# LayerNorm affine on ScalarE, the mask in eight bf16 matmul tiles, one rotary instruction, fewer waits, and a new order of calls

**Trace summary.** How to read it: one execution, slowest core, us unless ns; L and a number is a source line. 1 busy time by engine, 2 the same in 40 slices (tenths; PEclk the granted TensorE clock), 3 DMA queues, 4 the chain that set the end, 5 groups by cost and what they waited for, 6 DMA issues and landing times.

```text
span 487.0 us, 19888 instructions; the slowest of 8 cores (470.8 to 487.0 us)
## 1 busy us (share of the span) xinstructions
PE 437.0 (90%) x8230; PEld 358.1 (74%) x8230; DVE 388.4 (80%) x859; ACT 339.1 (70%) x607; POOL 322.1 (66%) x204
## 2 busy tenths in 40 slices
PE   4375899989999989999979999999999999999972
PEld 4154688868878877878858888878888878887862
DVE  3668778977898988898966898997898989894434
ACT  2343568757877778787774878787787867867645
POOL 3867687694796695696783796796697758554100
PEclk9967989999999999999997999999999999999998
DMA  7714133243244254134352143234223212311200
GB/s 133 181 39 106 41 100 79 70 110 85 59 113 98 58 101 101 46 90 104 64 89 69 52 114 102 58 98 111 57 68 101 56 42 72 79 35 39 66 1 22
DMA packets 32328, 37.84 MB, mean 78 GB/s; under 512 B 5232, under 2 KB 23024, under 8 KB 32240
## 3 DMA queue, kind: packets, MB, share of 16 engines
q1 hardware_dynamic: 32240, 36.58, 31.5%
HBM read 18.21 MB, written 0.26 MB: 38 GB/s over the span
## 4 chain that ended last, share of the span: by engine, by line
PE 82%; issue 7%; DVE 4%; ACT 4%; DMA 2%; POOL 2%; SPq 1%; ACTq 0%; DVEq 0%; POOLq 0%
PE ring L1082 44%; PE pj L1082 14%; PE sc L1082 10%; PE ring L1115 8%; PE ring L1154 5%; DMA qsc_sb<-qsc_dram 2%; PE ring L1225 1%; DVE norm_v L827 1%; ACT sq L575 1%; ACT qT L580 1%; ACT kT L580 1%; SPq L340 1%; DVE t L325 1%; POOL t L496 0%; POOL t L505 0%
## 5 line engine op out<-in xcount | busy, mean ns | idle before, releaser
L505 POOL TENSOR_TENSOR t<-t,norm_r 128x1024 f32<-128x1024 f32 x48 | 90.5, 1906 | 106.1 <-DVE norm_r L798 106.1
L496 POOL TENSOR_TENSOR t<-t 128x1024 f32<-128x1024 f32 x48 | 112.6, 2367 | 3.6 <-DVE t L325 3.6
L815 DVE TENSOR_TENSOR t<-pj,rot 128x512 f32<-128x512 f32 x96 | 66.1, 688 | 21.6 <-ACT sq L575 16.5
L575 ACT ACTIVATE sq<-pj 128x512 f32<-128x512 f32 x96 | 57.4, 598 | 33.1 <-PE pj L1082 32.7
L1082 PEld LDWEIGHTS ring<-pT,v 64*64 64x64 f32 x2304 | 53.6, 137 | 18.6 <-issue 16.4
L1082 PE MATMUL ring<-pT,v 64*64 64x32 f32 x2304 | 62.2, 225 | 3.7 <-issue 3.7
L325 DVE TENSOR_TENSOR t<-pj,rot 128x512 f32<-128x512 f32 x96 | 65.3, 680 | 0.0
L1082 PE MATMUL pj<-w_hi,xs_hi 128*128 128x512 f32 x96 | 46.9, 489 | 17.1 <-DVE xs_lo L955 13.2
L827 DVE TENSOR_REDUCE norm_v<-sq 128x32 f32<-128x2048 f32 x24 | 54.6, 2276 | 0.0
L515 POOL TENSOR_TENSOR pn<-e,den 128x1024 f32<-128x1024 f32 x24 | 45.8, 1908 | 13.0 <-DVE den L891 13.0
L1082 PE MATMUL ring<-pT,v_sb 64*64 64x32 f32 x768 | 52.0, 222 | 0.0
(11 more groups left out here) (119 smaller groups left out, 957.7 us busy)
## 6 DMA issues: line engine op xcount, KB each, us to landing
v<-v_sb SPq DMA_DIRECT2D x96, 128.0 KB, 2.4
wst<-wqkv_dram SPq DMA_DIRECT2D x66, 128.0 KB, 3.0
v<-v_sb SPq DMA_DIRECT2D x84, 64.0 KB, 2.0
wo_sb<-wo_dram SPq DMA_DIRECT2D x24, 128.0 KB, 3.0
wf_sb<-wf_dram SPq DMA_DIRECT2D x18, 134.5 KB, 2.5
wf_sb<-wf_dram SPq DMA_DIRECT2D x6, 134.0 KB, 3.4
qsc_sb<-qsc_dram SPq DMA_DIRECT2D x6, 128.0 KB, 6.1
v<-wqkv_dram SPq DMA_DIRECT2D x6, 128.0 KB, 4.9
```

What stands on the lines that cost most here:

```text
L496: nc.gpsimd.tensor_tensor(v, v, t2[:, g, :], ALU.add).then_inc(joined.sem, 1)
L505: nc.gpsimd.tensor_tensor(v, v, norm_r[:, n % NORMS, g * H:g * H + H].unsqueeze(2).to_broadcast([P, H, D]), ALU.mult).then_inc(normed.sem, 1)
L575: nc.scalar.activation(sq[:, c // 2, h:h + 512], pj[c % 2][:], ACT.Square).then_inc(squared.sem, 1)
L815: nc.vector.tensor_tensor(t1[:, n % 2, g, h:h + 512].rearrange("p (h d) -> p h d", h=heads), bank[:].rearrange("p (h d) -> p h d", h=heads ...
```

**Starting point.**

- time, median of 2 runs: 489.34 us (486.73 to 491.95)
- the profiled execution's own time: 488.82 us
- its span, slowest core (others from 470.8): 487.0 us
- granted TensorE clock, mean of that core: 0.965
- TensorE busy: 437.0 us, 90%
- VectorE busy: 388.4 us, 80%
- ScalarE busy: 339.1 us, 70%
- GpSimd busy: 322.1 us, 66%
- TensorE busy from 60 to 420 us: 348.1 of 360 us

**Task.**

```
xn = layernorm(x)                                   # x: (8, 512, 128)
s  = causal_attention(xn) @ out_w + out_b           # one head of 128, small
y  = xn
for i in range(6):                                  # DEPTH
    t = shift_tokens(y)                             # second half of the channels from the token before
    q, k, v = split(t @ Wqkv[i])                    # 16 heads of 64
    q, k = l2norm(q) * q_scale[i], l2norm(k) * k_scale[i]
    q, k = rotary(q, scale), rotary(k, 1 / scale)   # v * cos + rotate_half(v) * sin
    sim = 8 * q k^T  in windows of 32 tokens, each with the window before it, masked
    y = softmax(sim) v @ Wo[i] + y                  # residual: y, not t
    u = layernorm(shift_tokens(y)) * g[i] + b[i]
    a, gate = split(u @ W1[i] + b1[i])              # 2 x 341
    y = (a * gelu(gate)) @ W2[i] + b2[i] + y
out = x + s * silu(y)
```

**Change tried.**

- The LayerNorm affine goes from VectorE (`tensor_scalar`) to ScalarE (`activation` Identity with scale and bias), behind the copies of the probabilities and ahead of the Gelu.
- The mask, two bf16 matmuls of 128 x 128 weights by 512 columns, becomes eight of 64 rows by 32 columns of weights, by 512 columns.
- The two rotary products of a 512-column piece become one instruction with two outputs; the turn of the halves goes from that product's input to the read of GpSimd's sum.
- Waits that an earlier wait covers are taken out; score waits are by halves.
- The calls of TensorE, VectorE and SyncE are ordered anew, and the ring's banks with them.

```diff
-                for c in range(0, HD, 512):
-                    mm(sc[:, c:c + 512], eye_b[:], mask_sb[:, 0 if n % NT == 0 else 1, :], True, False)
+                for w in range(WPT):
+                    for half in range(2):
+                        r, c = slice(D * half, D * half + D), D * half + (W if w else 0)
+                        mm(sc[W * w:W * w + W, 512 * half:512 * half + 512], eye_b[r, c:c + W],
+                           mask_sb[r, 0 if n % NT == 0 else 1, :], True, False)
...
-                nc.vector.tensor_tensor(t1[:, n % 2, g, h:h + 512].rearrange("p (h d) -> p h d", h=heads),
-                                               bank[:].rearrange("p (h d) -> p h d", h=heads),
-                                               tab[:, 0].unsqueeze(1).to_broadcast([P, heads, D]), ALU.mult)
-                turned_product(nc.vector, n, g, h, bank[:]).then_inc(roped.sem, 1)
+                bank, heads = pj[c % 2], 512 // D
+                both = [P, 2, heads, D]
+                nc.vector.tensor_tensor(t12[:, n % 2:3:2 - n % 2, g, h:h + 512].rearrange("p k (h d) -> p k h d", h=heads),
+                                        bank[:].rearrange("p (h d) -> p h d", h=heads).unsqueeze(1).to_broadcast(both),
+                                        rot[:, n // NT % 2, :, n % NT, g, :].unsqueeze(2).to_broadcast(both),
+                                        ALU.mult).then_inc(roped.sem, 1)
...
+            def affine(n):
+                act.wait_ge(xhat_ready.sem, xhat_ready.of(n, 1))
+                if n % NT == 0:
+                    act.wait_ge(s_wf[n // NT % 2], 16 * WF_PIECES * (n // NT // 2 + 1))
+                if n:
+                    act.wait_ge(ring_filled, max(filled((kind, n - 1, 0)) for kind in ("GATE", "VALUE")))
+                nc.scalar.activation(la[:], bank_of(("SPREAD", n, 0))[:, 0:P], ACT.Identity, bias=vec_of(n, 2 * NCH + 2),
+                                     scale=vec_of(n, 2 * NCH + 1)).then_inc(affine_ready.sem, 1)
...
                 probabilities_out(s - 2, 1)
+                affine(s - 3)
                 gelu(s - 3, 0)
...
-                pe.wait_ge(pT_ready.sem, pT_ready.of(n, i // 2 + 1))
-                for r in range(2):
-                    pe.wait_ge(s_v2[r], 16 * v2_dmas(n))
+                if i % 2 == 0:
+                    pe.wait_ge(pT_ready.sem, pT_ready.of(n, i // 2 + 1))
+                if i == 0:
+                    for r in range(2):
+                        pe.wait_ge(s_v2[r], 16 * v2_dmas(n))
...
```

More of the change, by code:

```diff
@@ L57 @@
 CAUSAL = STEPS - 1
-DRAIN = 7
-SLOTS = range(-5, STEPS + DRAIN)
+DRAIN = 6
+SLOTS = range(-3, STEPS + DRAIN)
 WCH = 4
@@ L82 @@
 BANKS = 4
-BANK = {"Q": (0, 2,),
+BANK = {"Q": (1, 2,),
         "K": (0, 1,),
-        "PT": (0, 2,),
-        "V": (1, 3,),
+        "PT": (0, 1,),
+        "V": (1, 2,),
         "GATE": (1,),
@@ L89 @@
         "OUT": (2,),
-        "U": (0, 3,),
-        "A_QKV": (2,),
+        "U": (3, 0,),
+        "A_QKV": (3,),
         "A_SCORES": (3,),
[L93 to L96, removed]
+        "A_PT": (1,),
+        "A_MIX": (0,),
+        "A_OUT": (1,),
+        "MEAN": (0,),
         "VAR": (2,),
-        "SPREAD": (1,),
+        "SPREAD": (2,),
         "ATTN": (1,)}
@@ L102 @@
 for s in SLOTS:
-    JOBS += [("Q", s - 2, 1),
+    JOBS += [("V", s - 3, 1),
+             ("A_QKV", s - 1, 0),
+             ("MEAN", s - 4, 0),
+             ("Q", s - 2, 0),
+             ("Q", s - 2, 1),
              ("K", s - 2, 0),
+             ("A_PT", s - 2, 0),
+             ("A_SCORES", s - 1, 0),
              ("K", s - 2, 1),
-             ("A_OUT", s - 4, 0),
              ("VAR", s - 4, 0),
-             ("A_SCORES", s - 1, 0),
              ("A_MIX", s - 2, 0),
+             ("PT", s - 3, 0),
              ("SPREAD", s - 4, 0),
-             ("PT", s - 3, 0),
              ("PT", s - 3, 1),
              ("GATE", s - 4, 0),
+             ("VALUE", s - 4, 0),
              ("U", s - 3, 0),
              ("U", s - 3, 1),
-             ("VALUE", s - 4, 0),
              ("V", s - 2, 0),
+             ("A_OUT", s - 3, 0),
              ("OUT", s - 4, 0),
[L119 to L124, removed]
+             ("ATTN", s - 3, 0)]
 JOBS = [job for job in JOBS if (causal if job[0].startswith("A_") else valid)(job[1])]
@@ L181, in build @@
         xs_hi, xs_lo = sb("xs_hi", [P, NT, P], F32R), sb("xs_lo", [P, NT, P], F32R)
-        sq, t1, t2 = sb("sq", [P, 2, HD]), sb("t1", [P, 2, 2, HD]), sb("t2", [P, 2, HD])
+        sq, t12 = sb("sq", [P, 2, HD]), sb("t12", [P, 3, 2, HD])
+        t1, t2 = t12[:, 0:2], t12[:, 2]
         norm_r = sb("norm_r", [P, NORMS, 2 * H])
@@ L432, in _ @@
             for s in SLOTS:
[L433 to L438, removed]
+                duplicate_values(s + 2, 1)
+                load_pieces(s + 2, 2)
+                load_pieces(s + 2, 3)
+                duplicate_values(s + 2, 0)
+                load_pieces(s + 3, 0)
+                load_pieces(s + 3, 1)
             for t in range(NT):
@@ L494, in join @@
                 pool.wait_ge(roped.sem, roped.of(n, 2 * g + 2))
-                v = t1[:, n % 2, g, :]
-                nc.gpsimd.tensor_tensor(v, v, t2[:, g, :], ALU.add).then_inc(joined.sem, 1)
+                v = t1[:, n % 2, g, :].rearrange("p (h s d) -> p h s d", h=H, s=2)
+                turned = t2[:, g, :].rearrange("p (h s d) -> p h s d", h=H, s=2)[:, :, ::-1, :]
+                nc.gpsimd.tensor_tensor(v, v, turned, ALU.add).then_inc(joined.sem, 1)
             def normalise(n, g):
@@ L500, in normalise @@
                     return
-                pool.wait_ge(norms_made.sem, norms_made.of(n, CHAIN))
                 pool.wait_ge(joined.sem, joined.of(n, g + 1))
+                if g == 0:
+                    pool.wait_ge(norms_made.sem, norms_made.of(n, CHAIN))
                 v = t1[:, n % 2, g, :].rearrange("p (h d) -> p h d", h=H)
@@ L588, in queries @@
                 job = ("Q", n, j)
-                if n:
+                act.wait_ge(ring_filled, filled(job))
+                if n and j == 0:
                     act.wait_ge(scored.sem, scored.of(n - 1, 1))
-                evacuate(job, qT[:, 4 * j:4 * j + 4, :], quad(job), q_ready)
+                nc.scalar.activation(qT[:, 4 * j:4 * j + 4, :], quad(job), ACT.Copy).then_inc(q_ready.sem, 1)
             def keys(n, j):
@@ L597, in keys @@
                 job, c = ("K", n, j), W + P * (n % NT)
-                if n:
+                act.wait_ge(ring_filled, filled(job))
+                if n and j == 0:
                     act.wait_ge(scored.sem, scored.of(n - 1, 1))
-                evacuate(job, kT[:, 4 * j:4 * j + 4, c:c + P], quad(job), k_ready)
+                nc.scalar.activation(kT[:, 4 * j:4 * j + 4, c:c + P], quad(job), ACT.Copy).then_inc(k_ready.sem, 1)
             def probabilities_out(n, j):
@@ L606, in probabilities_out @@
                 job = ("PT", n, j)
-                if n:
+                act.wait_ge(ring_filled, filled(job))
+                if n and j == 0:
                     act.wait_ge(valued.sem, valued.of(n - 1, 2))
-                evacuate(job, pT[:, 4 * j:4 * j + 4, :], quad(job), pT_ready)
+                nc.scalar.activation(pT[:, 4 * j:4 * j + 4, :], quad(job), ACT.Copy).then_inc(pT_ready.sem, 1)
             def values_copy(n, j):
@@ L619, in values_copy @@
                     act.wait_ge(valued.sem, valued.of(n - 2, 2))
-                evacuate(job, v_sb[:, n % 2, 512 * j:512 * j + 512], bank_of(job)[:], v_ready)
+                nc.scalar.activation(v_sb[:, n % 2, 512 * j:512 * j + 512], bank_of(job)[:], ACT.Copy).then_inc(v_ready.sem, 1)
             def values_out(n, j):
@@ L637, in exponentials @@
                 nc.scalar.activation(e[:], e[:], ACT.Exp).then_inc(exp_made.sem, 1)
+            def affine(n):
+                if not valid(n):
+                    return
+                act.wait_ge(xhat_ready.sem, xhat_ready.of(n, 1))
[5 more added lines that the diff above has]
+                                     scale=vec_of(n, 2 * NCH + 1)).then_inc(affine_ready.sem, 1)
             def gelu(n, j):
@@ L643, in gelu @@
                 if j == 0:
-                    act.wait_ge(s_wf[n // NT % 2], 16 * WF_PIECES * (n // NT // 2 + 1))
                     act.wait_ge(ring_filled, filled(("GATE", n, 0)))
+                    if n % NT == 0:
+                        act.wait_ge(s_wf[n // NT % 2], 16 * WF_PIECES * (n // NT // 2 + 1))
                     if n:
@@ L683, in centred_squares @@
                     return
+                act.wait_ge(centred.sem, centred.of(n, 1))
                 if n:
                     act.wait_ge(ring_filled, filled(("VAR", n - 1, 0)))
-                act.wait_ge(centred.sem, centred.of(n, 1))
                 nc.scalar.activation(lq[:], lc[:], ACT.Square).then_inc(lsq_ready.sem, 1)
@@ L805, in rope @@
                 g, h = c // 2, 512 * (c % 2)
+                dve.wait_ge(squared.sem, squared.of(n, c + 1))
                 if c == 0:
```

(120 more changed lines are left out.)

15 lines of the change are left out of this document (removed).

**Outcome.** New time over old: 1.1669, so slower.

| | before | after |
|---|---|---|
| time, median | 489.49 us (10 runs, 480.94 to 498.37) | 565.23 us (12 runs, 562.23 to 568.91) |
| ratio to before | | 1.1669 (95%: 1.1598 to 1.174), slower |
| VectorE busy, profiled core | 388.4 us | 460.0 us |
| TensorE busy | 437.0 us | 438.7 us |
| mean granted TensorE clock of that core | 0.965 | 0.920 |

The kernel is 76 us, or 3.2 us per step, slower by the medians, and about 81 us by the ratio. Some executions show a lower granted clock on the cores of one die and take longer; medians count all runs and ratios leave these out, so a ratio is not always the quotient of the two medians. The page of the kernel after: the span, busy times, shares of the chain of waits, and the rotary product.

A forecast was written before the change was run, and what follows sets the result against it. TensorE was taken to bound the kernel, at 82% of the chain of waits. Mask -7, covered waits -7, GATE wait +12 and layer-output wait +2 us summed to 0: 489 us, range 473 to 503.

The forecast's parts named there:

- VectorE's part of the change: VectorE loses the affine and some rotary-pair time; counted as nothing because TensorE does not wait for VectorE.
- maximum and subtraction coming closer to the layer's output: Last score quarter moves behind half of the values, closing in on the layer output: 0.1 us per step, 2 us added.
- the 0.4 us per step that it set as the most: Full wait at the layer's output in the strongest slower case, beside 0.75 us per step ahead of GATE; 509 us.
- The wait ahead of GATE: TensorE stalls for the affine, on ScalarE behind the second probabilities copy: 0.5 us per step taken, 12 us added.
- the upper bound that was given: TensorE's stall ahead of GATE was put at up to 0.75 us per step.
- The mask: On TensorE's queue, eight tiles side by side cost some 0.3 us instead of 0.59: 0.3 us per step, 7 us saved.
- The rotary pair: On VectorE, some of 2 x 0.69 us per pair saved; counted as nothing, since TensorE does not wait for it.
- Waits already covered by an earlier one: About a dozen covered waits per step leave TensorE's queue: 0.3 us per step, 7 us saved.

**Why the prediction was wrong.**

The forecast was 489 us, no change, with a range of 473 to 503 us; the kernel took 565.23 us.

- **The main cause, missed outright.** The prediction put VectorE's part of the change at nothing because TensorE did not wait for it, and never asked where the reordered instructions would fall beside GpSimd's. The norm chain is nine short VectorE instructions that make the inverse norms of q and k. The new order puts the norm chain right behind the sums of squares, where GpSimd adds the rotary products and splits weights, and lets GpSimd's normalisation start before VectorE makes the low part of the next input. Three VectorE instructions that took 0.22, 0.18 and 0.29 us took 1.45, 1.48 and 1.45 us: 88.6 us more over 24 steps. With the chain moved early in the old kernel and nothing else changed it took 563.14 us, ratio 1.1512 (1.143 to 1.1595), though there the third instruction took only 0.46 us and the three 52 us more; with the placement alone undone in the new kernel it took 517.75 us. That the three are long because of GpSimd and not by their place as such is shown: with GpSimd's sums cut to 64 of 1024 columns two of the three fell to 0.37 and 0.18 us where they stood, and with GpSimd's normalisation held back the third fell to 0.29 us. The old trace held the sign: one of its 24 first steps of the chain met a GpSimd sum and took 1.40 us, where the median was 0.17. How the lost time divides is shown less firmly. The ratio fell from 1.1669 to 1.0968 with the sums cut and to 1.1327 with the normalisation held back, 0.070 and 0.034, against 0.108 with the chain put back, each uncertain by about 0.01. That points to the waits for GpSimd as nearly all of what the placement costs the new kernel, but with the sums cut GpSimd also has 96 us less to do, and no run has the chain ahead of the maxima and the gated values with all waits for GpSimd gone.
- **How it reached the end.** Maxima, gated values, subtraction, layer output and the low part of the next step's input stand behind the chain on VectorE. TensorE waited 31.8 us for the low part and 21.8 us for the gated values, and its share of the chain of waits fell from 82% to 39%. With the placement alone made in the old kernel it waited 50.2 us for the gated values and was itself busy 24.6 us longer, at a lower granted clock (0.890 on the profiled core instead of 0.965). The prediction did reckon with maximum and subtraction coming closer to the layer's output, but took 2 us for it, by the old duration of everything ahead; the 0.4 us per step that it set as the most has no row behind it.
- **The wait ahead of GATE (the first half of the hidden layer): right mechanism, longer as a wait, smaller as a cost.** Forecast were 12 us for the affine on ScalarE behind the copies of the probabilities. TensorE waited 30.1 us for it in the new kernel and 18.1 us with the norm chain put back (0.75 us per step, the upper bound that was given). As a cost it is less than as a wait: with the affine also back on VectorE the ratio was 1.0475 (1.039 to 1.0559) against 1.0589 (1.0504 to 1.0673), some 6 us and not clear of noise, and 13.9 us of waiting for the copies themselves took its place.
- **The mask: right, but smaller.** Forecast were 7 us; the eight tiles, 387 ns each in the mean, do run side by side, 0.41 us per step instead of 0.59, and the matmuls' busy time went from 14.2 to 9.8 us, 4.4 us less.
- **The rotary pair: counted at nothing.** The two products took 1.29 us from start to end, overlapping by 0.08 us, and the one takes 1.22 us. No run has this alone.
- **Waits already covered by an earlier one, 7 us forecast for taking them out.** No run has them alone. Nothing of a gain can be seen.
- **TensorE's order, not examined.** With the norm chain back, TensorE still waited 14.3 us for normalised q and k, whose transposes for k now stand ahead of a projection, and VectorE waited 32.6 us for the scores (8.3 us in the old kernel), whose last quarter stands behind half of the values. Of the 28 us that remained over the old kernel some 6 may be the affine's; the rest is not divided further by any run.

The remaining losses seem to hide behind the main one: the placement alone costs 73 us in the old kernel, undoing it gains only 47 us in the new one, and all differences together are 76 us.

**What to carry to other kernels.**

A place in one engine's order is also a place beside another engine. Before short VectorE instructions with all operands in SBUF are moved, look on the timeline at what GpSimd runs there; keep them in its idle stretches, or delay GpSimd's start with a wait when it has slack. In the trace, an instruction whose mean grew without any change of shape and whose end sticks to another engine's end is waiting, though it is shown as busy.

**What the runs showed of the hardware.**

- A 32-column VectorE instruction of 0.18 us took up to 1.75 us beside a GpSimd instruction of 1.84 us. In the last three steps, where no weights are split beside it, it took 0.18 us again: 182 ns is the smallest of its 24 durations, 1736 the median.
- Whether an instruction waited went with its operands. `tensor_scalar` in SBUF waited; the old affine, also a `tensor_scalar` but from PSUM, took 0.41 us in the middle of GpSimd's sums (271.95 against 270.84 to 275.53), and the rotary product (one input in PSUM) and the reductions kept their times too. That a one-input instruction waits at all fits the Trainium skill, VectorE: DVE Perf Modes, section "Mode 2×_2P — use both read ports for one tensor"; that it was in this mode no run here shows.
- GpSimd did not get slower for it: its sums took 2367 ns each before and 2360 after.
- TensorE's granted clock was lower in the slower kernels: 0.965 in the mean before, 0.920 after, 0.890 in the old kernel with the norm chain early. In a slot of the last TensorE stood idle for 2.98 us; the clock was then 0.50 of full speed (1.2 GHz) from 278 to 281 us, and 16 matmuls of 128 columns took 3.54 us. In the new kernel the same 16 took 1.95 us at the full 2.4 GHz behind a wait of 1.63 us. Idle time alone does not order the stretches, though: in the new kernel TensorE was busy for 70.92 us at a clock of 0.97 from 150 to 240 us, and for 76.73 us at 0.91 from 330 to 420 us. So a wait can cost TensorE some of its pace as well; what decides whether it does stays open here.
